# Graph attention with a mask: the mask taken on the scores in PSUM ahead of two exponentials, with the packing of the adjacency in front of both

## The chip, the cores and the metric

The kernel runs on one core of one Trainium2 chip. The metric is the device time of one execution in microseconds (us); several executions are timed and the median is quoted, and one further execution is recorded by the hardware profiler.

## What is computed

There are N = 8192 nodes with D = 256 features and a 0/1 adjacency matrix of 8192 x 8192 (about 0.2% ones and the diagonal). Cut to what matters:

```python
Qn = cos_normalize(x @ Wq.T)                    # (8192, 128)
Kn = cos_normalize(x @ Wk.T)
att = softmax(where(adj > 0, Kn @ Qn.T, -9e15), axis=1)
prop = att @ x
prop = m * prop + (1 - m) * x                   # m: the row has a neighbour
out = layernorm(x + 0.5 * prop + 0.5 * x)       # over the features
```

The scores are cosines, so that the exponential needs no maximum taken off: the kernel computes exp(score), makes it zero where there is no edge, and divides by the row's sum at the end.

## The kernel before

**Tiling.** The 8192 rows are worked in 16 blocks of 512 rows (`BLOCKS`, `ROWS`), and for each block the 8192 columns in 32 steps of 256 (`STEPS`, `STEP` = 2 tiles of 128 nodes). A step has: the scores, transposed, into PSUM (128 x 1024 fp32 in `sc`, two buffers), their exponential into `ex` (fp32, four slots, `EB` = 4), the mask on it, its split into a high half `ph` (fp16) and a low half `pl` = `ex` - `ph` (fp16), and the product of both halves with the node features `xc`, which adds up in `acc` over the 32 steps. There are 16 x 32 = 512 steps.

**TensorE** runs, per step n, `scores` (six matmuls of 512 columns, L699 to L701) and then the weighted sum of an earlier step (`weighted`, L732 and L733), three steps behind (`LAG`), so that the work of the other engines on a step has three steps of time. In the first block the lag is two (`LAG_0`).

**The first block does more.** Projections, norms and splits of Q, K and x for all nodes are computed in the 32 steps of block 0, each four steps ahead of its use (`AHEAD`). One iteration n of that loop has, in each engine's own queue, in this order:

- TensorE: `scores(n)`, half of `weighted_0(n-2)`, `project(n+4)` (L674, waits for `normed`, the normalisation of n+3), the other half, `transpose(n+3)` (L686).
- ScalarE: `split(n+2)` (L330, L334), `exps(n)` (L357), `high(n-1)` (L352), `pack` (L346), `square(n+4)` (L325), `x_high(n)` (L339).
- VectorE: `normalise(n+3)` (L446, waits for `rn_ready`), `split(n+2)` (L454, L456), `masks(n)` (L471), `low(n-1)` (L477), `sum_squares(n+4)` (L438 and L440, waits for `squared`), and in odd iterations `transpose_mask` (L462).
- GpSimd: `x_less(n)` (L294), `inverse_norm(n+4)` (L287, the power -1/2 of the sums, waits for `clamped`), `x_low(n)` (L300).

Each engine works its queue strictly in this order; semaphores tie the queues together. In iteration n = 1 ScalarE has two more `pack` behind `x_high`.

**The later blocks** repeat turns of eight steps (`TURN`). ScalarE per step: `exps(n)`, `high(n-1)`, `pack`. VectorE: `masks(n)`, `low(n-1)`, every second step `transpose_mask`. At the third step of a block (s = 2), behind those three, ScalarE copies the sums of the block before out of `acc` (`copy_acc`, L374; in block 1 `copy_acc_0`, L366), and the weighted product at s = 3, the first of the new block, waits for these copies (`acc_copied`), tile by tile. VectorE then does that block's layer norm in pieces at s = 3 to 7.

**The adjacency** comes as int32 by DMA in chunks of two steps (`load_adj`, on SyncE's queue, released by `adj_packed`), is made int8 by `pack` (Sign, on ScalarE) and turned in 32 x 32 blocks by `transpose_mask`. `masks(n)` needs the turned chunk (`mask_ready`) and the exponential (`exp_done`). SyncE also stores the K halves of each block (`k_split`) in block 0 and, before it loads chunks for block 1 beyond the first, waits for the last of these stores.

**Semaphores of the steps below:** `scores(n)` waits until the buffer of n-2 has been read (`exp_done`); `exps(n)` waits for `scores_ready` and for the slot of `ex` (`lo_done`); `high(n)` waits for `masked` and for the slot of `ph` (`av_done`); `low(n)` waits for `hi_done`; `weighted(n)` for `hi_done` and `lo_done`.

Of the kernel before, what the change touches and what calls it, by code (L numbers as in the profile page):

```python
# [7 lines left out]
ALU, ACT, AX = mybir.AluOpType, mybir.ActivationFunctionType, mybir.AxisListType  # L8


def adjacency_attention(nc, x, x_t, adj, w_t_q, w_t_k, out):
# [19 lines left out]
    STEP = 2  # L31
# [24 lines left out]
    with ctx:  # L56
        def sb(name, shape, dt):
            return ctx.enter_context(nc.sbuf_tensor(name, shape, dt))

        def sem(name):  # L60
            return ctx.enter_context(nc.semaphore(name))
# [17 lines left out]
        minus_half = sb("minus_half", [P, TB], FP32)  # L79
# [25 lines left out]
        sc = ctx.enter_context(nc.psum_tensor("sc", [P, 2, STEP, ROWS], FP32))  # L105
# [31 lines left out]
        adj_packed, mask_ready = sem("adj_packed"), sem("mask_ready")  # L137
        scores_ready, exp_done, masked = sem("scores_ready"), sem("exp_done"), sem("masked")
        hi_done, lo_done, av_done = sem("hi_done"), sem("lo_done"), sem("av_done")
# [26 lines left out]
        def wait(eng, s, value):  # L166
            if not isinstance(value, int) or value > 0:
                eng.wait_ge(s, value)
# [152 lines left out]
        def _(act):  # L321
            def square(h):
                act.wait_ge(projected, h + 1)
                wait(act, summed, h)
                nc.scalar.activation(sq, qk_p(h), ACT.Square).then_inc(squared, 1)  # L325
# [15 lines left out]
            def pack(n_c, slot, part):  # L341

                g = GROUPS // 2
                if part == 0:
                    wait(act, mask_ready, n_c - CHUNK_STEPS)
                nc.scalar.activation(packed[:, slot, g * part:g * (part + 1), :], raw[slot][:, g * part:g * (part + 1), :],  # L346
                                     ACT.Sign).then_inc(adj_packed, 1)

            def high(n, slot):
                wait(act, av_done, n - EB + 1)  # L350
                act.wait_ge(masked, n + 1)
                nc.scalar.copy(ph[:, slot, :], ex[:, slot, :]).then_inc(hi_done, 1)  # L352

            def exps(n, s):
                act.wait_ge(scores_ready, n + 1)
                wait(act, lo_done, n - EB + 1)
                nc.scalar.activation(ex[:, s % EB, :], sc[:, (s + 1) % 2].rearrange("p a n -> p (a n)"), ACT.Exp,  # L357
                                     scale=1.0 / SCALE ** 2).then_inc(exp_done, 1)

            def copy_acc_0():  # L360

# [25 lines left out]
            for n in range(STEPS):  # L387
                if n + 2 < STEPS:
                    split(n + 2)
                exps(n, n)  # L390
                if n > 0:
                    high(n - 1, (n - 1) % EB)
                if n > 1:
                    c = n // CHUNK_STEPS + 1
                    if n % CHUNK_STEPS == 0:
                        act.wait_ge(adj_loaded[c % 2], LOAD * (c // 2 + 1))
                    pack(CHUNK_STEPS * c, c % 2, n % CHUNK_STEPS)
                if n + AHEAD < STEPS:
                    square(n + AHEAD)
                x_high(n)  # L400
                if n == 1:

                    act.wait_ge(adj_loaded[1], LOAD)
                    for part in range(2):
                        pack(CHUNK_STEPS, 1, part)

            def turn(i, m0):
                n0 = STEPS * i + m0
                for s in range(TURN):
                    n = n0 + s  # L410
                    exps(n, s)
                    high(n - 1, (s - 1) % EB)
                    last = isinstance(n, int) and n >= TOTAL - CHUNK_STEPS
                    if not last:
                        c = s // CHUNK_STEPS + 1
                        if s % CHUNK_STEPS == 0:
                            act.wait_ge(adj_loaded[c % 2], (LOAD // 4) * (n0 + 4 * (c // 2 + 1)))
                        pack(n0 + CHUNK_STEPS * c, c % 2, s % CHUNK_STEPS)
                    if isinstance(m0, int) and m0 == 0 and s == LAG - 1:
                        if isinstance(i, int) and i == 1:  # L420
                            copy_acc_0()
                        else:
                            copy_acc(i - 1)
            turns(act, turn, last_apart=True)
            high(TOTAL - 1, (TOTAL - 1) % EB)
            act.wait_ge(x_loaded, LOAD * BLOCKS)
            act.wait_ge(y_free, LOAD * BLOCKS)
            for t in range(TB):
# [6 lines left out]
        def _(dve):  # L435
            def sum_squares(h):
                dve.wait_ge(squared, h + 1)
                nc.vector.reduce_sum(ss[:], sq.rearrange("p (a h) -> p a h", h=H), AX.X).then_inc(summed, 1)  # L438
                dve.wait_ge(summed, h + 1)
                nc.vector.tensor_scalar(ss_c[:], ss[:], NORM_MIN_SQ, SCALE ** -2, ALU.max, ALU.mult)\  # L440
                  .then_inc(clamped, 1)
# [23 lines left out]

            def masks(n, n_c, s):
                slot, pair = s // CHUNK_STEPS % 2, s % CHUNK_STEPS
                dve.wait_ge(exp_done, n + 1)
                dve.wait_ge(mask_ready, n_c + CHUNK_STEPS)
                both = ex[:, s % EB, :].rearrange("p (a n) -> p a n", a=STEP)  # L470
                nc.vector.scalar_tensor_tensor(  # L471
                    both, mask[:, slot, :, STEP * pair:STEP * (pair + 1)].rearrange("p n a -> p a n"), 0.0,
                    both, ALU.is_gt, ALU.mult).then_inc(masked, 1)

            def low(n, slot):
                dve.wait_ge(hi_done, n + 1)
                nc.vector.tensor_tensor(pl[:, slot, :], ex[:, slot, :], ph[:, slot, :], ALU.subtract)\  # L477
                  .then_inc(lo_done, 1)

# [180 lines left out]
        def _(pe):  # L660
# [29 lines left out]
            kk2 = kk[:].rearrange("p a n -> p (a n)")  # L690

            def scores(n, m0, s, k_off):
                wait(pe, exp_done, n - 1)
                for u in range(STEP):
                    at = P * (STEP * m0 + STEP * s + u)
                    q_hi, q_lo = qh[:, bass.ds(at, P)], ql[:, bass.ds(at, P)]
                    k_hi, k_lo = kk2[:, bass.ds(k_off, ROWS)], kk2[:, bass.ds(k_off + ROWS, ROWS)]
                    place = sc[:, (s + 1) % 2, u, :]
                    nc.tensor.matmul(place, q_hi, k_hi, start=True, stop=False)  # L699
                    nc.tensor.matmul(place, q_hi, k_lo, start=False, stop=False)  # L700
                    last = nc.tensor.matmul(place, q_lo, k_hi, start=False, stop=True)  # L701
                last.then_inc(scores_ready, 1)
# [138 lines left out]
```

## Time and profile before

| | |
|---|---|
| time before, median of 3 runs | 2097.39 us (2095.82 to 2097.72) |
| the profiled execution | 2096.97 us, its span 2095.2 us |
| TensorE busy | 2072.3 us, 99% |
| VectorE busy | 1568.2 us, 75% |
| ScalarE busy | 1577.9 us, 75% |
| GpSimd busy | 135.4 us, 6% |
| HBM traffic | 148 GB/s over the span |

Busy is the time in which an engine had an instruction in work; matmuls overlap in their pipeline, so a gap of a tenth of a microsecond on TensorE doesn't show in its busy share. The span runs from the first to the last instruction; 1.77 us of the profiled execution lie outside it. Line numbers (L471) are those of the kernel before.

### The profile page before, as it was taken

The numbers are of one execution on the slowest core, as the hardware profiler recorded it, in microseconds if no ns is written. First come the engines' busy times: TensorE is split into PE (matmuls) and PEld (weight loads), VectorE is DVE, ScalarE is ACT, GpSimd is POOL, SyncE is SP. The second block draws the span as 40 slices with busy tenths as digits, with TensorE's granted clock in tenths as the row PEclk, the third lists the DMA queues.
The fourth block names the chain that finished last, engine by engine and source line by source line (L and its number), as shares of the span: only waits on it lengthen the run. The fifth ranks groups of instructions, "written<-read, shape, count | busy, mean of one in ns | idle before, by whom it ended". The sixth has DMA issues, their size and how long they took to land.

```text
span 2095.2 us, 38809 instructions
## 1 busy us (share of the span) xinstructions
PE 2072.3 (99%) x12160; PEld 1212.9 (58%) x12160; DVE 1568.2 (75%) x1915; ACT 1577.9 (75%) x1727; POOL 135.4 (6%) x123
## 2 busy tenths in 40 slices
PE   7999999999999999999999999999999999999998
PEld 5777555555555555555555555555555555555676
DVE  6888877768686776867768686776868677686776
ACT  6777777777777777777777777777777777777775
POOL 4455000000000000000000000000000000000000
PEclk9999999999999999999999999999999999999999
DMA  9777866767667676766767666676766767676673
GB/s 191 196 187 186 167 140 131 166 136 156 134 142 156 131 163 138 156 131 140 160 126 165 140 150 136 140 162 130 158 140 133 156 136 163 131 156 140 137 151 65
DMA packets 557398, 310.16 MB, mean 148 GB/s; under 512 B 20272, under 2 KB 545584, under 8 KB 557360
## 3 DMA queue, kind: packets, MB, share of 16 engines
q1 hardware_dynamic: 556624, 309.15, 68.7%
q10 hardware_dynamic: 736, 0.52, 0.1%
q8 instruction: 21, 0.34, 0.1%
q14 instruction: 17, 0.14, 0.0%
HBM read 297.53 MB, written 12.06 MB: 148 GB/s over the span
## 4 chain that ended last, share of the span: by engine, by line
PE 97%; DMA 1%; DVE 1%; issue 0%; ACT 0%; SPq 0%; POOL 0%; POOLq 0%; DVEq 0%; ACTq 0%
PE acc L732 37%; PE acc L733 19%; PE sc L701 10%; PE sc L700 10%; PE sc L699 10%; PE acc L674 3%; PE acc L744 1%; PE acc L743 1%; PE acc L745 1%; PE acc L718 1%; PE acc L722 1%; PE acc L720 1%; PE acc L686 1%; DMA k_split<-acc_s 0%; DMA raw<-adj 0%
## 5 line engine op out<-in xcount | busy, mean ns | idle before, releaser
L732 PE MATMUL acc<-xc,ph 128*128 (+1 forms) x3584 | 1189.0, 379 | 1.9 <-ACT acc_s L366 1.9
L471 DVE SCALAR_TENSOR_TENSOR ex<-mask,ex 128x1024 f32<-128x1024 int8 x512 | 646.2, 1262 | 480.7 <-ACT ex L357 478.8
L733 PE MATMUL acc<-xc,pl 128*128 (+1 forms) x3584 | 976.9, 273 | 0.0
L357 ACT ACTIVATE ex<-sc 128x1024 f32<-128x1024 f32 x512 | 524.7, 1025 | 461.1 <-PE sc L701 460.1
L477 DVE TENSOR_TENSOR pl<-ex,ph 128x1024 f16<-128x1024 f32 x512 | 624.8, 1220 | 0.0
L732 PEld LDWEIGHTS acc<-xc,ph 128*128 128x128 f16 x3584 | 350.6, 98 | 425.5 <-issue 2.3
L346 ACT ACTIVATE packed<-raw 128x1024 int8<-128x1024 int32 x512 | 542.5, 1060 | 1.7 <-DMA raw<-adj 1.7
L352 ACT CAST ph<-ex 128x1024 f16<-128x1024 f32 x512 | 531.7, 1038 | 0.4 <-DVE ex L471 0.4
L733 PEld LDWEIGHTS acc<-xc,pl 128*128 128x128 f16 x3584 | 350.7, 98 | 87.8
L699 PE MATMUL sc<-kk,qh 128*128 (+1 forms) x1024 | 388.1, 379 | 0.0
L700 PE MATMUL sc<-kk,qh 128*128 (+1 forms) x1024 | 388.1, 379 | 0.0
L701 PE MATMUL sc<-kk,ql 128*128 (+1 forms) x1024 | 388.1, 379 | 0.0
L462 DVE STREAM_TRANSPOSE mask<-packed 128x512 int32<-128x512 int32 x256 | 180.1, 703 | 0.8 <-ACT packed L346 0.8
L701 PEld LDWEIGHTS sc<-kk,ql 128*128 (+1 forms) x1024 | 100.2, 98 | 120.8
L699 PEld LDWEIGHTS sc<-kk,qh 128*128 (+1 forms) x1024 | 100.2, 98 | 114.0 <-DVE kk L456 0.2
L313 POOL TENSOR_TENSOR rstd<-var_e,minus_half 128x4 f32<-128x4 f32 x15 | 28.9, 1928 | 1747.1 <-DVE var_e L534 1747.1
L700 PEld LDWEIGHTS sc<-kk,qh 128*128 (+1 forms) x1024 | 100.2, 98 | 66.3
L674 PE MATMUL acc<-w_t,xt 128*128 128x256 f32 x256 | 63.9, 394 | 9.1 <-DMA w_t<-w_t_k 5.5
L718 PE MATMUL acc<-xc,ph 128*128 128x256 f16 x256 | 69.8, 273 | 0.7 <-DVE pl L477 0.6
L744 PE MATMUL acc<-xc,ph 128*128 (+1 forms) x256 | 69.8, 273 | 0.0
L722 PE MATMUL acc<-xc,pl 128*128 128x256 f16 x256 | 69.8, 273 | 0.0
L745 PE MATMUL acc<-xc,pl 128*128 (+1 forms) x256 | 69.8, 273 | 0.0
(75 smaller groups left out, 789.2 us busy)
## 6 DMA issues: line engine op xcount, KB each, us to landing
raw<-adj SPq DMA_DIRECT2D x1024, 256.0 KB, 4.6
x_row<-x SPq DMA_DIRECT2D x96, 128.0 KB, 3.7
xt<-x_t SPq DMA_DIRECT2D x15, 512.0 KB, 5.9
out<-y SPq DMA_DIRECT2D x60, 128.0 KB, 3.9
y<-x SPq DMA_DIRECT2D x32, 128.0 KB, 2.7
k_split<-acc_s SPq DMA_DIRECT2D x14, 256.0 KB, 5.3
kk<-k_split SPq DMA_DIRECT2D x14, 256.0 KB, 4.2
xt<-x_t SPq DMA_DIRECT2D x2, 256.0 KB, 4.1
```

The lines of the kernel that those rows point to most:

```text
L346: nc.scalar.activation(packed[:, slot, g * part:g * (part + 1), :], raw[slot][:, g * part:g * (part + 1), :], ACT.Sign).then_inc(adj_packe ...
L352: nc.scalar.copy(ph[:, slot, :], ex[:, slot, :]).then_inc(hi_done, 1)
L357: nc.scalar.activation(ex[:, s % EB, :], sc[:, (s + 1) % 2].rearrange("p a n -> p (a n)"), ACT.Exp, scale=1.0 / SCALE ** 2).then_inc(exp_d ...
L462: nc.vector.transpose(mask[:, slot].rearrange("p r b -> p (r b)").bitcast(INT32), packed[:, slot].rearrange("p g w -> p (g w)").bitcast(IN ...
L471: nc.vector.scalar_tensor_tensor(both, mask[:, slot, :, STEP * pair:STEP * (pair + 1)].rearrange("p n a -> p a n"), 0.0, both, ALU.is_gt, ...
L477: nc.vector.tensor_tensor(pl[:, slot, :], ex[:, slot, :], ph[:, slot, :], ALU.subtract)\
L674: last = nc.tensor.matmul(qk_p(h)[:, 2 * H * j:2 * H * (j + 1)], xt[:, b % 2, d, at:at + P], w_t[:, d, :], start=(d == 0), stop=(d == DH - 1))
L699: nc.tensor.matmul(place, q_hi, k_hi, start=True, stop=False)
L700: nc.tensor.matmul(place, q_hi, k_lo, start=False, stop=False)
L701: last = nc.tensor.matmul(place, q_lo, k_hi, start=False, stop=True)
L732: nc.tensor.matmul(acc[:, t, :], ph[:, slot, cols], x_both, start=(first and u == 0), stop=False)
L733: last = nc.tensor.matmul(acc[:, t, 0:D], pl[:, slot, cols], x_hi_u, start=False, stop=(stop and u == STEP - 1))
```

## The change

The mask moves ahead of the exponential, and from SBUF to PSUM. `pack` now takes Sign(adj - 0.5), so that the mask holds +1 and -1. VectorE takes min(mask x 1e5, score) straight from PSUM into `ex`: the score where there is an edge, -1e5 elsewhere. ScalarE then runs the exponential twice on that: once into `ph` (fp16, in place of the cast of the masked exponential) and once into `ex`, in place (fp32). `masks(n)` waits for the scores, `exps(n)` for the mask, `low(n)` for the second exponential; `scores(n)` waits for the masks of n-2, where it waited for the exponentials. In ScalarE's queue `pack` moves in front of the two exponentials, and `high` is gone, so that `square` and `x_high` of the first block stand behind both exponentials of the same step, and `copy_acc` too.

```diff
@@ pack
                 nc.scalar.activation(packed[...], raw[slot][...],
-                                     ACT.Sign).then_inc(adj_packed, 1)
-
-            def high(n, slot):
+                                     ACT.Sign, bias=minus_half[:, 0:1]).then_inc(adj_packed, 1)
+
+            def exps(n, s):
+                slot = s % EB
+                act.wait_ge(masked, n + 1)
                 wait(act, av_done, n - EB + 1)
-                act.wait_ge(masked, n + 1)
-                nc.scalar.copy(ph[:, slot, :], ex[:, slot, :]).then_inc(hi_done, 1)
-
-            def exps(n, s):
-                act.wait_ge(scores_ready, n + 1)
-                wait(act, lo_done, n - EB + 1)
-                nc.scalar.activation(ex[:, s % EB, :], sc[:, (s + 1) % 2]..., ACT.Exp,
-                                     scale=1.0 / SCALE ** 2).then_inc(exp_done, 1)
+                nc.scalar.activation(ph[:, slot, :], ex[:, slot, :], ACT.Exp, scale=1.0 / SCALE ** 2).then_inc(hi_done, 1)
+                nc.scalar.activation(ex[:, slot, :], ex[:, slot, :], ACT.Exp, scale=1.0 / SCALE ** 2).then_inc(exp_done, 1)
@@ block 0, ScalarE
                     split(n + 2)
-                exps(n, n)
-                if n > 0:
-                    high(n - 1, (n - 1) % EB)
                 if n > 1:
                     ...
                     pack(CHUNK_STEPS * c, c % 2, n % CHUNK_STEPS)
+                exps(n, n)
                 if n + AHEAD < STEPS:
                     square(n + AHEAD)
@@ later blocks, ScalarE
                     n = n0 + s
-                    exps(n, s)
-                    high(n - 1, (s - 1) % EB)
                     ...
                         pack(n0 + CHUNK_STEPS * c, c % 2, s % CHUNK_STEPS)
+                    exps(n, s)
                     if isinstance(m0, int) and m0 == 0 and s == LAG - 1:
@@ VectorE
             def masks(n, n_c, s):
-                dve.wait_ge(exp_done, n + 1)
+                dve.wait_ge(scores_ready, n + 1)
                 dve.wait_ge(mask_ready, n_c + CHUNK_STEPS)
-                both = ex[:, s % EB, :].rearrange("p (a n) -> p a n", a=STEP)
+                wait(dve, lo_done, n - EB + 1)
                 nc.vector.scalar_tensor_tensor(
-                    both, mask[...], 0.0,
-                    both, ALU.is_gt, ALU.mult).then_inc(masked, 1)
+                    ex[:, s % EB, :]..., mask[...], FAR,
+                    sc[:, (s + 1) % 2], ALU.mult, ALU.min).then_inc(masked, 1)
             def low(n, slot):
-                dve.wait_ge(hi_done, n + 1)
+                dve.wait_ge(exp_done, n + 1)
@@ TensorE
             def scores(n, m0, s, k_off):
-                wait(pe, exp_done, n - 1)
+                wait(pe, masked, n - 1)
```

## Rows read from the trace of the kernel before

**Rows 1.** The page, busy time of each engine, its share of the span, instructions

```profile
PE 2072.3 (99%) x12160; PEld 1212.9 (58%) x12160; DVE 1568.2 (75%) x1915; ACT 1577.9 (75%) x1727; POOL 135.4 (6%) x123
```

**Rows 2.** Three stretches: window, length, busy PE, PEld, DVE, ACT, POOL, clock, DMA

```profile
10.00:20.00 10.00, 7.07 (x37) 4.85 (x36) 6.40 (x16) 5.62 (x11) 3.13 (x4) 1.00 1.14 209
...
38.27:193.81 155.54, 155.48 (x1051) 120.09 (x1049) 135.18 (x189) 116.87 (x176) 78.15 (x76) 1.00 0.75 187
222.00:2062.00 1840.00, 1840.00 (x10590) 1035.88 (x10588) 1366.46 (x1615) 1402.23 (x1474) 28.92 (x15) 1.00 0.69 145
```

**Rows 3.** Timeline of VectorE in block 0: start, duration, engine, line [idle before <-releaser]

```profile
56.94 0.69 DVE L446 TENSOR_TENSOR acc_s<-acc,rn 128x512 f32<-128x512 f32 x1 [0.47 <-POOL rn L287]
...
58.21 1.90 DVE L471 SCALAR_TENSOR_TENSOR ex<-mask,ex 128x1024 f32<-128x1024 int8 x1
...
61.17 0.67 DVE L438 TENSOR_REDUCE ss<-acc_s 128x4 f32<-128x512 f32 x1
...
63.16 0.69 DVE L446 TENSOR_TENSOR acc_s<-acc,rn 128x512 f32<-128x512 f32 x1 [1.12 <-POOL rn L287]
```

**Rows 4.** Timeline of GpSimd in the same stretch

```profile
56.87 1.16 POOL L300 TENSOR_TENSOR xc<-x_row,xc 128x510 f16<-128x510 f32 x1
57.99 1.04 POOL L294 TENSOR_TENSOR y<-y 128x510 f32<-128x510 f32 x1
62.12 1.01 POOL L287 TENSOR_TENSOR rn<-ss_c,minus_half 128x4 f32<-128x4 f32 x1 [3.09 <-DVE ss_c L440]
```

**Rows 5.** Timeline of ScalarE in the same stretch

```profile
57.52 1.04 ACT L352 CAST ph<-ex 128x1024 f16<-128x1024 f32 x1
58.45 1.06 ACT L346 ACTIVATE packed<-raw 128x1024 int8<-128x1024 int32 x1
```

**Rows 6.** Timeline, the first square on ScalarE and the sum behind it on VectorE

```profile
9.07 0.60 ACT L325 ACTIVATE acc_s<-acc 128x512 f32<-128x512 f32 x1 [6.04 <-PE acc L674]
...
9.70 0.69 DVE L438 TENSOR_REDUCE ss<-acc_s 128x4 f32<-128x512 f32 x1 [9.70 <-ACT acc_s L325]
```

**Rows 7.** Lines L446 and L471: durations in ns, min/median/max, over the whole span

```profile
L446 DVE TENSOR_TENSOR acc_s<-acc,rn x32: 652/691/693, 11.8 to 193.8; 128x512 f32<-128x512 f32 x32
...
L471 DVE SCALAR_TENSOR_TENSOR ex<-mask,ex x512: 1203/1225/2004, 22.2 to 2077.5; 128x1024 f32<-128x1024 int8 x171
```

**Rows 8.** Groups by line and form: busy us, mean ns of one, idle before

```profile
L515 DVE SCALAR_TENSOR_TENSOR y<-acc_s,r_half,y 128x255 f32<-128x255 f32 x60 | 24.4, 468 | 0.0
...
L615 DVE SCALAR_TENSOR_TENSOR y<-acc,r_half,y 128x255 f32<-128x255 f32 x4 | 1.9, 483 | 0.4 <-ACT y L430 0.3
L430 ACT ACTIVATE y<-x_row,x_fac 128x256 f32<-128x256 f32 x4 | 1.9, 504 | 6.8 <-DVE x_fac L606 6.8
```

**Rows 9.** Timeline at the end: the last mask on VectorE, the cast behind it

```profile
2077.47 1.22 DVE L471 SCALAR_TENSOR_TENSOR ex<-mask,ex 128x1024 f32<-128x1024 int8 x1 [1.56 <-ACT ex L357]
...
2078.78 1.04 ACT L352 CAST ph<-ex 128x1024 f16<-128x1024 f32 x1 [0.41 <-DVE ex L471]
```

**Rows 10.** Timeline of VectorE at the start of block 0

```profile
20.95 0.69 DVE L446 TENSOR_TENSOR acc_s<-acc,rn 128x512 f32<-128x512 f32 x1 [0.49 <-POOL rn L287]
...
25.35 0.69 DVE L446 TENSOR_TENSOR acc_s<-acc,rn 128x512 f32<-128x512 f32 x1 [1.12 <-POOL rn L287]
...
31.30 0.71 DVE L462 STREAM_TRANSPOSE mask<-packed 128x512 int32<-128x512 int32 x1 [0.85 <-ACT packed L346]
```

**Rows 11.** Timeline at the turn from block 0 to block 1

```profile
209.18 0.38 PE L699 MATMUL sc<-kk,qh 128*128 128x512 f16 x1
...
219.96 1.06 ACT L346 ACTIVATE packed<-raw 128x1024 int8<-128x1024 int32 x1 [1.72 <-DMA raw<-adj]
```

**Rows 12.** Timeline at the start of block 2: ScalarE, and TensorE's weight load

```profile
342.66 1.02 ACT L357 ACTIVATE ex<-sc 128x1024 f32<-128x1024 f32 x1 [0.98 <-PE sc L701]
...
345.47 2.04 ACT L374 COPY acc_s<-acc 128x512 f32<-128x512 f32 x4
...
346.10 0.10 PEld L732 LDWEIGHTS acc<-xc,ph 128*128 128x128 f16 x1 [0.16 <-ACT acc_s L374]
```

More of the change, by code:

```diff
@@ L44, in adjacency_attention @@
     SCALE = 16.0
+    FAR = 1e5
     NORM_MIN_SQ = 1e-4 ** 2
@@ L346, in pack @@
                 nc.scalar.activation(packed[:, slot, g * part:g * (part + 1), :], raw[slot][:, g * part:g * (part + 1), :],
-                                     ACT.Sign).then_inc(adj_packed, 1)
-            def high(n, slot):
+                                     ACT.Sign, bias=minus_half[:, 0:1]).then_inc(adj_packed, 1)
+            def exps(n, s):
+                slot = s % EB
+                act.wait_ge(masked, n + 1)
                 wait(act, av_done, n - EB + 1)
-                act.wait_ge(masked, n + 1)
-                nc.scalar.copy(ph[:, slot, :], ex[:, slot, :]).then_inc(hi_done, 1)
-            def exps(n, s):
-                act.wait_ge(scores_ready, n + 1)
-                wait(act, lo_done, n - EB + 1)
-                nc.scalar.activation(ex[:, s % EB, :], sc[:, (s + 1) % 2].rearrange("p a n -> p (a n)"), ACT.Exp,
-                                     scale=1.0 / SCALE ** 2).then_inc(exp_done, 1)
+                nc.scalar.activation(ph[:, slot, :], ex[:, slot, :], ACT.Exp, scale=1.0 / SCALE ** 2).then_inc(hi_done, 1)
+                nc.scalar.activation(ex[:, slot, :], ex[:, slot, :], ACT.Exp, scale=1.0 / SCALE ** 2).then_inc(exp_done, 1)
             def copy_acc_0():
@@ L424, in _ @@
             turns(act, turn, last_apart=True)
-            high(TOTAL - 1, (TOTAL - 1) % EB)
             act.wait_ge(x_loaded, LOAD * BLOCKS)
@@ L467, in masks, with low @@
                 slot, pair = s // CHUNK_STEPS % 2, s % CHUNK_STEPS
-                dve.wait_ge(exp_done, n + 1)
-                dve.wait_ge(mask_ready, n_c + CHUNK_STEPS)
-                both = ex[:, s % EB, :].rearrange("p (a n) -> p a n", a=STEP)
-                nc.vector.scalar_tensor_tensor(
-                    both, mask[:, slot, :, STEP * pair:STEP * (pair + 1)].rearrange("p n a -> p a n"), 0.0,
-                    both, ALU.is_gt, ALU.mult).then_inc(masked, 1)
-            def low(n, slot):
-                dve.wait_ge(hi_done, n + 1)
+                dve.wait_ge(scores_ready, n + 1)
+                dve.wait_ge(mask_ready, n_c + CHUNK_STEPS)
+                wait(dve, lo_done, n - EB + 1)
+                nc.vector.scalar_tensor_tensor(
+                    ex[:, s % EB, :].rearrange("p (a n) -> p a n", a=STEP),
+                    mask[:, slot, :, STEP * pair:STEP * (pair + 1)].rearrange("p n a -> p a n"), FAR,
+                    sc[:, (s + 1) % 2], ALU.mult, ALU.min).then_inc(masked, 1)
+            def low(n, slot):
+                dve.wait_ge(exp_done, n + 1)
                 nc.vector.tensor_tensor(pl[:, slot, :], ex[:, slot, :], ph[:, slot, :], ALU.subtract)\
```

## The prediction, made before the result was known

> **What bounds the kernel now.** I read the page first, for the busy shares: TensorE is busy for 99% of the span, VectorE and ScalarE for 75% each [rows 1]. So an edit on VectorE or ScalarE costs or gains something only where TensorE comes to wait. The chain of waits runs along TensorE nearly throughout, and the question is where it would stop doing so. The busy times of stretches show two regimes. In blocks 1 to 15 TensorE is busy for 1840.00 of 1840.00 us, VectorE for 1366 and ScalarE for 1402 [rows 2]: some 3.9 us per step (480 steps in about 1870 us), of which ScalarE has 3.0 filled. In block 0 the rhythm is 155.54 us for 25 iterations = 6.22 us, VectorE 135.18 us full [rows 2].
>
> The timelines of block 0 show that its TensorE rhythm has a rival already. VectorE's normalisation starts at 56.94 and again at 63.16, both times released by GpSimd, 6.22 apart [rows 3]. Between them lies a ring: normalise and split (1.27 us, to the mask's start at 58.21), mask, low, sum of squares (61.17), GpSimd's power (62.12), normalise. ScalarE isn't in that ring: its square is done before VectorE asks for it, because the exponential that VectorE waits for stands at the head of ScalarE's iteration, and VectorE spends 3 us on mask and low meanwhile.
>
> **The change, part by part.**
>
> *Steady steps (blocks 1 to 15).* ScalarE's work per step is as before: cast and exponential (1.04 [rows 5] and 1.02 [rows 12]) become two exponentials of the same size from SBUF; I take 1.04 for each, the cast's, which reads the same tile. The pack gets a bias per partition. The nearest row is the scaled copy of L430, 504 ns for 256 elements; square and cast without such an operand give (1040 - 600)/512 = 0.86 ns per element, hence 380 ns for 256 [rows 5, 6, 8]. So about 0.1 us per pack, 0 at the least; ScalarE goes from 3.0 to 3.1 of 3.9 us. No gain is possible here, as TensorE has no gap.
>
> The mask now reads PSUM. The same instruction with one operand from PSUM took 483 ns against 468 from SBUF [rows 8], so I take 1.225 [rows 7] + 0.015 = 1.24 us. The bounds: 1.20 (the shortest there is) and 1.90 (as beside GpSimd [rows 3]). VectorE stays at 74%. The chain of a step is mask 1.24, two exponentials about 1.97, low 1.2, with hand-overs and a wait for the next mask ahead of low: under 7 us, where three steps give 11.7. The new wait of `scores(n)` on the mask of n-2 has two steps, 7.8 us, for a mask of 1.24. Both cost nothing; if the cover went, each us late would be paid 480 times.
>
> *Block 0, the main term.* The mask of n needs nothing from ScalarE any more, but both exponentials of n need that mask, and `square(n+4)` stands behind both in ScalarE's queue. `sum_squares(n+4)` on VectorE waits for it, GpSimd's power for that, `normalise(n+4)` for that, and `masks(n+1)` stands behind that in VectorE's queue. So ScalarE is now inside the ring:
> - normalise and split to the mask's start: 58.21 - 56.94 = 1.27 [rows 3];
> - mask 1.24 and the hand-over to ScalarE, 2078.78 - (2077.47 + 1.22) = 0.09 [rows 9]: 1.33;
> - first exponential to second, and second to square, 58.45 - 57.52 = 0.93 each, the pace of back-to-back instructions [rows 5]: 1.86, take 1.87;
> - square to the sum on VectorE: 9.70 - 9.07 = 0.63 [rows 6];
> - sum, clamp, GpSimd: 62.12 - 61.17 = 0.95 [rows 3, 4];
> - power to the next normalise: 63.16 - 62.12 = 1.04 [rows 3, 4].
>
> The sum is 7.09 us against 6.22. Low (1.2) and the turning of the mask (0.7) hide in VectorE's waits for the square and the power; pack and `split` on ScalarE hide while it waits for the mask. TensorE has 6.22 of work and waits 0.87 at `project(n+4)`, which needs the normalisation that opens the iteration, so nothing lets TensorE run ahead. From the normalisation at 38.27 to that at 193.81 are 25 iterations: 25 x 0.87 = 21.7.
>
> Ahead of them: iteration 0 began at 20.95 and ended at 25.35; with the ring, 20.95 + 7.09 = 28.04, +2.7. In iteration 1 the turning of the mask waited for two packs, to 31.30 [rows 10]; these stand behind square and `x_high`. Now square starts at 28.04 + 1.27 + 1.33 + 1.87 = 32.5, the packs (0.5 and 0.5 later) end at 35.5, the turning at 36.2, where VectorE reached its next normalisation at 31.9: +4.3. Iteration 2 is 7.09 where it took 6.34: +0.75. Together 5.05. From the last rhythmic normalisation on, TensorE's lag stays: **block 0 costs 26.8 us**.
>
> Here a rule and a row meet. Before, the mask that starts at 58.21 takes 1.90, and it overlaps GpSimd's op of 57.99 to 59.03 [rows 3, 4]; elsewhere its median is 1.225, its maximum 2.0, while L446, which has one operand in PSUM, runs from 56.94 beside GpSimd's op of 56.87 and is never over 693 ns [rows 4, 7]. I therefore give the new mask 1.24 there too. The Trainium skill (SBUF — State Buffer, section "SBUF: two separate sides") says that VectorE and GpSimd share one pair of ports under an exclusive lock, which a VectorE op takes in a two-port mode or with two SBUF inputs; by that rule, with which the trace agrees, the new mask with one SBUF input is free of it, and the sum is as above; without it the ring would have the second rival's 7.8 us.
>
> *The turn to block 1.* Before, the pack at 219.96 waited 1.72 us for a load [rows 11]; the load hangs on SyncE's queue behind the last K store, so it keeps its distance from the last split, and moves by about 26.4. The pack comes 10.78 after the first scores of the block (209.18); the copy began 0.97 behind it and TensorE's first weighted product 1.5 behind it. Now two exponentials stand between pack and copy: 1.87 more, and 0.1 for the pack, less about 0.4 because the load hangs on VectorE's split, which moves a little less than TensorE. I take **+1.7**; 0 if the quieter DMA queues bring the load earlier, 2.0 at most.
>
> *The starts of blocks 2 to 15.* At s = 2 the copies stood behind exponential, high and pack, and began 345.47 - 342.66 = 2.81 after the scores. Now: mask and hand-over 1.33, exponentials 0.93 + 0.96: 3.22, 0.41 later. Before, the first weight load waited 0.16 us for the first copy (346.10), which cost nothing yet, as the matmul came on time at 346.27. At 346.51 and 0.17 behind it that matmul comes 0.4 late. Between 0.3 and 0.4; I take 0.37, 14 times: **+5.2**. Later copies follow every 0.48 us, tiles every 0.65, so only the first is late.
>
> *The end.* The last low was ready about 0.5 before TensorE asked; the chain behind the last scores is exp, mask, high, low before, and mask, exp, exp, low now, of the same length. Nothing.
>
> *Sum.* 26.8 + 1.7 + 5.2 = 33.7. The profiled execution took 2096.97 (span 2095.2 and 1.77 around it), 0.4 under the median of 2097.39. 2096.97 + 33.7 = 2130.7; I say 2131, 1.6% slower.
>
> **The rivals.** Within 0.2% (4 us) a measurement of this kernel can't tell a change from none.
>
> 1. *The forecast*, 2131, 0.74; its own range is 2122 to 2140 (ring 6.9 to 7.3, that is 5 us down or 6 up; small terms 2 to 4).
> 2. *The mask is held up by GpSimd in PSUM form too.* GpSimd's ops would end about 2.15 after normalise, and the mask 1.08 behind that, as in rows 3 and 4 (60.11 - 59.03): 0.72 per iteration over 28 iterations, +20: 2151. For it speaks only that the old mask was held; against it the 693 ns of L446. 0.11.
> 3. *Block 0 is hidden.* If the square somehow came before VectorE needs it, only the block starts pay: 2096.97 + 6.9 = 2104. The order of the queue speaks against it. 0.07.
> 4. *Not slower.* In block 0 the old mask lost 0.65 to GpSimd. If the ring of VectorE and GpSimd, not TensorE, set the 6.22, the shorter mask frees it. TensorE's own gap per iteration is about 0.06, so at best 28 x 0.06 = 1.7, and 1.9 if the load at block 1 comes in time, which needs the two exponentials to stay out of the ring: 2093.4. It decides from a square done less than 2.1 us behind the mask. 0.05.
> 5. *A drop of TensorE's clock.* TensorE would idle 0.87 of 7.09 us in block 0. Before, the granted clock stood at 1.00 (2.4 GHz) over the stretch from 10 to 20 us with TensorE busy for 7.07 of it [rows 2]. If it fell to 1.2 GHz, block 0 would double its TensorE part: far over 2200. 0.03, with table loads between Sign and Exp, which before share one load.
>
> **How the numbers follow.** 0.74 around 2131, 0.11 at 2151, 0.07 at 2104, 0.05 at 2093, 0.03 far above. To hold 8 in 10 the range takes the forecast and the second rival: 2114 to 2152. Slower by over 0.2%: 0.91 (1, 2, 5 and half of 3); within 0.2%: 0.06; faster: 0.03.
>
> **What would show it.** In the profile after: normalisations (L446's successor) 7.1 us apart in block 0, each released by GpSimd; the sum of squares waiting for ScalarE's square each time, about 1.4 us; TensorE idle some 25 us in all before the first scores of block 1, at `project`; the mask at 1.24 us there, not 1.9; the first weighted product of each later block waiting for the copy, 14 times 0.4. If the distance is 7.8 with masks of 1.9, it is rival 2; if it stays 6.2, I have misread ScalarE's queue. In the middle of a block nothing must change: if TensorE idles there, the step's chain is longer than I think and the forecast is far too low.

## The result and the profile after

| | before | after |
|---|---|---|
| median | 2097.05 us (4 runs, 2095.82 to 2097.72) | 2131.18 us (4 runs, 2130.24 to 2131.58) |
| ratio | 1 | 1.0162 (95%: 1.0149 to 1.0174) |
| profiled execution, span | 2096.97, 2095.2 us | 2130.24, 2128.4 us |

The changed kernel is 1.6% slower. (The median before counts one run more than the one that the forecast started from.) Lines have moved: the normalisation L446 is L443, the mask L471 is L468, the sum L438 is L435, the square L325 is L327, the power L287 is L289, the projection L674 is L672, the weighted product L732 is L730, the pack L346 is L349. The exponentials are L357 (into `ph`) and L358 (in place).

The page, busy times and the chain of work by engine:

```profile
PE 2081.4 (98%) x12160; PEld 1214.5 (57%) x12160; DVE 1552.3 (73%) x1915; ACT 1637.0 (77%) x1727; POOL 120.1 (6%) x123
...
PE 86%; DVE 5%; issue 4%; ACT 3%; POOL 2%; DMA 0%; ACTq 0%; SPq 0%; DVEq 0%; POOLq 0%
```

Against [rows 1], ScalarE gained 59 us of work, and that is not where 33 us of span went: the chain now leaves TensorE for VectorE, ScalarE and GpSimd in 10% of the span. Where, the stretches tell (columns as in [rows 2]):

```profile
44.01:220.10 176.09, 157.86 (x1052) 120.32 (x1051) 120.22 (x188) 114.69 (x176) 78.02 (x76) 1.00 0.64 164
...
255.00:2098.00 1843.00, 1841.76 (x10590) 1034.76 (x10588) 1366.76 (x1610) 1460.93 (x1472) 15.12 (x15) 1.00 0.68 145
```

The first stretch holds the 25 iterations of block 0 that [rows 2] shows in 155.54 us. TensorE's busy time there is nearly the old one (157.86 against 155.48) and the stretch is 20.6 us longer. In the second, blocks 1 to 15, TensorE has 1.2 us idle in 1843, although ScalarE is busy for 79% of the time and not 76%. Since a busy TensorE can hide short gaps, the starts of the masks tell more: from step 64, the first of block 2, to step 504, near the end, there are 1717.71 us (364.49 to 2082.20) where there were 1714.05 (336.01 to 2050.06). This stretch holds the starts of 14 blocks, and an experiment below shows that all of the 3.7 us is theirs. One iteration of block 0 on VectorE, then ScalarE, then GpSimd:

```profile
51.06 0.69 DVE L443 TENSOR_TENSOR acc_s<-acc,rn 128x512 f32<-128x512 f32 x1 [0.47 <-POOL rn L289]
...
52.33 1.21 DVE L468 SCALAR_TENSOR_TENSOR ex<-mask,sc 128x1024 f32<-128x1024 int8 x1
...
56.09 0.69 DVE L435 TENSOR_REDUCE ss<-acc_s 128x4 f32<-128x512 f32 x1 [1.42 <-ACT acc_s L327]
...
58.10 0.69 DVE L443 TENSOR_TENSOR acc_s<-acc,rn 128x512 f32<-128x512 f32 x1 [1.12 <-POOL rn L289]
```

```profile
53.57 1.06 ACT L357 ACTIVATE ph<-ex 128x1024 f16<-128x1024 f32 x1 [2.46 <-DVE ex L468]
54.54 1.04 ACT L358 ACTIVATE ex<-ex 128x1024 f32<-128x1024 f32 x1
55.48 0.58 ACT L327 ACTIVATE acc_s<-acc 128x512 f32<-128x512 f32 x1
```

```profile
52.10 1.04 POOL L296 TENSOR_TENSOR x_row<-x_row 128x510 f32<-128x510 f32 x1
57.06 1.01 POOL L289 TENSOR_TENSOR rn<-ss_c,minus_half 128x4 f32<-128x4 f32 x1 [3.92 <-DVE ss_c L437]
```

The normalisations stand 58.10 - 51.06 = 7.04 us apart. Follow the starts around the ring: normalisation 51.06, mask 52.33 (1.27), first exponential 53.57 (1.24), square 55.48 (1.91), sum 56.09 (0.61), power 57.06 (0.97), normalisation 58.10 (1.04). Each is released by the one before it, or stands behind it in its queue; the sum waits 1.42 us for the square, and TensorE waits for the normalisation. The waits of TensorE in block 0 (us in total, times, longest):

```profile
PE acc L672 <- DVE acc_s L443: 18.2, 25, 0.7
```

The mask begins beside a GpSimd operation (52.10 to 53.14) and takes 1.21 us; over the whole span it is never slower than 1223 ns, where [rows 7] had 2004:

```profile
L468 DVE SCALAR_TENSOR_TENSOR ex<-mask,sc x512: 1202/1220/1223, 22.7 to 2109.6; 128x1024 f32<-128x1024 int8 x171
```

**The turn to block 1**, ScalarE and then TensorE, and TensorE of the kernel before at the same place:

```profile
246.11 1.15 ACT L349 ACTIVATE packed<-raw,minus_half 128x1024 int8<-128x1024 int32 x1 [2.33 <-DMA raw<-adj]
...
249.06 1.05 ACT L366 COPY acc_s<-acc 128x512 f32<-128x512 f32 x2
```

```profile
249.77 0.58 PE L730 MATMUL acc<-xc,ph 128*128 128x512 f16 x1 [3.73 <-ACT acc_s L366]
...
250.36 0.63 PE L730 MATMUL acc<-xc,ph 128*128 128x512 f16 x1
...
251.00 0.63 PE L730 MATMUL acc<-xc,ph 128*128 128x512 f16 x1
```

```profile
221.64 0.38 PE L732 MATMUL acc<-xc,ph 128*128 128x512 f16 x1 [1.87 <-ACT acc_s L366]
...
221.96 0.38 PE L732 MATMUL acc<-xc,ph 128*128 128x512 f16 x1
```

The pack waits for its load, both exponentials stand behind it and the copy behind them, so the first weighted product of block 1 waits 3.73 us where it waited 1.87. After that wait the products with `ph` come 0.64 us apart (251.00 - 250.36) where they came 0.32 apart. Two stretches with a low clock (eighth figure) show why, one here and one in iteration 1, behind a wait of 4.82 us at the projection:

```profile
249.70:253.00 3.30, 3.23 (x11) 1.51 (x12) 1.96 (x7) 3.30 (x5) 0.00 (x0) 0.55 0.13 29
...
30.00:35.00 5.00, 5.00 (x17) 3.48 (x16) 2.92 (x4) 3.92 (x5) 0.85 (x2) 0.58 0.59 132
```

**The start of block 2**: the mask, the copy, and TensorE's first weight load and matmul behind it, to be held against [rows 12]:

```profile
372.19 1.22 DVE L468 SCALAR_TENSOR_TENSOR ex<-mask,sc 128x1024 f32<-128x1024 int8 x1 [0.92 <-PE sc L699]
```

```profile
375.44 1.05 ACT L374 COPY acc_s<-acc 128x512 f32<-128x512 f32 x2
```

```profile
376.06 0.10 PEld L730 LDWEIGHTS acc<-xc,ph 128*128 128x128 f16 x1 [0.59 <-ACT acc_s L374]
```

```profile
376.06 0.39 PE L730 MATMUL acc<-xc,ph 128*128 128x512 f16 x1
```

From the mask, which the scores release, to the copy it is 3.25 us. Before it was 2.81 from the exponential, which they released then. The weight load waits 0.59 (0.16 before). Before, it began at 346.10 and its matmul, on time, at 346.27; now both begin at 376.06. So 0.17 us of the copy's delay of 0.44 were slack, and about 0.27 reached TensorE.

**The sum against the difference of the spans, 33.2 us:**

| term | forecast | measured | read from |
|---|---|---|---|
| iteration 0 begins later | 0 | 0.5 | normalisation 20.95, now 21.41 |
| iterations 0 to 2 | 5.05 | 5.3 | normalisation 38.27, now 44.01, less 0.46 |
| 25 iterations | 21.7 | 20.6 | 220.16 - 44.01 = 176.15 against 155.54 |
| tail of block 0 | 0 | -0.1 | first scores of block 1: 209.18, now 235.45 |
| turn to block 1 | 1.7 | 3.3 | what the scores of step s = 2 of block 2 release: 342.66, now 372.19 (+29.53), less +26.27 |
| starts of blocks 2 to 15 | 5.2 | 3.7 | the rest |
| sum | 33.7 | 33.2 | |

### The profile page after: what moved, and what is told of

Same layout as the page of the kernel before. It is cut to its first block, busy times and chain, and to the rows that moved or that the text cites. A ratio compares the mean times of both kernels' runs of the same rounds, so it can differ in the third digit from the quotient of the medians.

```text
span 2128.4 us, 38415 instructions
## 1 busy us (share of the span) xinstructions
PE 2081.4 (98%) x12160; PEld 1214.5 (57%) x12160; DVE 1552.3 (73%) x1915; ACT 1637.0 (77%) x1727; POOL 120.1 (6%) x123
## 4 chain that ended last, share of the span: by engine, by line
PE 86%; DVE 5%; issue 4%; ACT 3%; POOL 2%; DMA 0%; ACTq 0%; SPq 0%; DVEq 0%; POOLq 0%
PE acc L730 35%; PE acc L731 18%; PE sc L699 9%; PE sc L698 9%; PE sc L697 9%; DVE ex L468 2%; ACT ex L358 2%; POOL rn L289 1%; PE acc L741 1%; PE acc L743 1%; PE acc L742 1%; DVE ss L435 1%; ACT acc_s L327 1%; DVE ql L451 1%; DVE acc_s L453 0%
## 5 line engine op out<-in xcount | busy, mean ns | idle before, releaser
L730 PE MATMUL acc<-xc,ph 128*128 (+1 forms) x3584 | 1190.5, 379 | 5.0 <-ACT acc_s L366 3.7
L731 PE MATMUL acc<-xc,pl 128*128 (+1 forms) x3584 | 977.5, 273 | 0.0
L468 DVE SCALAR_TENSOR_TENSOR ex<-mask,sc 128x1024 f32<-128x1024 int8 x512 | 624.2, 1219 | 478.2 <-PE sc L699 477.9
L357 ACT ACTIVATE ph<-ex 128x1024 f16<-128x1024 f32 x512 | 541.0, 1057 | 459.9 <-DVE ex L468 459.9
L730 PEld LDWEIGHTS acc<-xc,ph 128*128 128x128 f16 x3584 | 350.9, 98 | 433.7 <-ACT acc_s L374 7.6
L349 ACT ACTIVATE packed<-raw,minus_half 128x1024 int8<-128x1024 int32 x512 | 582.1, 1137 | 4.5 <-DMA raw<-adj 4.5
L358 ACT ACTIVATE ex<-ex 128x1024 f32<-128x1024 f32 x512 | 533.2, 1041 | 0.0
L315 POOL TENSOR_TENSOR rstd<-var_e,minus_half 128x4 f32<-128x4 f32 x15 | 15.1, 1008 | 1763.7 <-DVE var_e L532 1763.7
L672 PE MATMUL acc<-w_t,xt 128*128 128x256 f32 x256 | 66.5, 406 | 29.8 <-DVE acc_s L443 24.1
L672 PEld LDWEIGHTS acc<-w_t,xt 128*128 128x128 f32 x256 | 48.9, 200 | 43.0 <-issue 31.1
L741 PE MATMUL acc<-xc,ph 128*128 (+1 forms) x256 | 69.8, 273 | 0.0
L742 PE MATMUL acc<-xc,ph 128*128 (+1 forms) x256 | 69.8, 273 | 0.0
```

The costliest lines, as they stand in the source:

```text
L357: nc.scalar.activation(ph[:, slot, :], ex[:, slot, :], ACT.Exp, scale=1.0 / SCALE ** 2).then_inc(hi_done, 1)
L358: nc.scalar.activation(ex[:, slot, :], ex[:, slot, :], ACT.Exp, scale=1.0 / SCALE ** 2).then_inc(exp_done, 1)
L468: nc.vector.scalar_tensor_tensor(ex[:, s % EB, :].rearrange("p (a n) -> p a n", a=STEP), mask[:, slot, :, STEP * pair:STEP * (pair + 1)].r ...
L672: last = nc.tensor.matmul(qk_p(h)[:, 2 * H * j:2 * H * (j + 1)], xt[:, b % 2, d, at:at + P], w_t[:, d, :], start=(d == 0), stop=(d == DH - 1))
L730: nc.tensor.matmul(acc[:, t, :], ph[:, slot, cols], x_both, start=(first and u == 0), stop=False)
L731: last = nc.tensor.matmul(acc[:, t, 0:D], pl[:, slot, cols], x_hi_u, start=False, stop=(stop and u == STEP - 1))
```

## The experiments

Each kernel is compared with the kernel before on the same chip; ratios are to that. The theory was that ScalarE's queue, which holds the square behind both exponentials, sets the rhythm of 7.04 us, and that the rest is lost where `copy_acc` stands behind them. The rivals: the length of the operations themselves, the load at the turn, or TensorE's clock.

### The square in front of the exponentials

```diff
@@ block 0, ScalarE, the changed kernel
-                exps(n, n)
                 if n + AHEAD < STEPS:
                     square(n + AHEAD)
+                exps(n, n)
                 x_high(n)
```

> The changed kernel with one swap in block 0: square(n+4) ahead of the two exponentials of n. Theory (the ring through ScalarE's queue): the square no longer waits for the mask, so the ring falls from 7.05 to 1.27 + 1.13 + 1.14 + 0.95 + 1.04 = 5.5 us and TensorE sets the rhythm again at 6.2. Of the 26.3 us that block 0 grew by, all but the 0.5 us of a later start come back; the turn to block 1 and the block starts keep their price. About 2131.2 - 25.5 = 2106 us, 2103 to 2108; VectorE's sum of squares waits for ScalarE no more. If the rhythm comes to 6.16 instead of 6.22, TensorE alone had not set the rhythm before the change, and it is 2104. Rival (the second exponential, the PSUM mask or the pack in front cost the time themselves, wherever the square stands): 2131 as it is, rhythm 7.05.

Measured: 2105.09 us, ratio 1.0042 (1.0028 to 1.0057), as expected in time; the rhythm is neither of the two that were expected. VectorE, then ScalarE:

```profile
46.49 0.69 DVE L443 TENSOR_TENSOR acc_s<-acc,rn 128x512 f32<-128x512 f32 x1 [0.47 <-POOL rn L289]
...
52.57 0.69 DVE L443 TENSOR_TENSOR acc_s<-acc,rn 128x512 f32<-128x512 f32 x1 [1.12 <-POOL rn L289]
```

```profile
49.93 0.60 ACT L327 ACTIVATE acc_s<-acc 128x512 f32<-128x512 f32 x1 [1.49 <-PE acc L672]
50.42 1.05 ACT L357 ACTIVATE ph<-ex 128x1024 f16<-128x1024 f32 x1
51.37 1.05 ACT L358 ACTIVATE ex<-ex 128x1024 f32<-128x1024 f32 x1
```

The rhythm is 6.08 us. All operations have their old length and only one has moved: the order of the queue was the cause. It is also below the 6.22 of the kernel before, which the sum had taken for TensorE's work. Here the square is released by TensorE's projection, and between 100 and 160 us neither TensorE nor its weight loads wait for anything. 6.08 is therefore TensorE's own work per iteration. The wait at the turn (3.78 us) stayed.

### The square between the exponentials, and the pack behind them

```diff
@@ block 0, ScalarE, the changed kernel; one edit per kernel
-    exps(n, n); square(n + AHEAD)
+    first exponential; square(n + AHEAD); second exponential
...
-    pack(...); exps(n, n)
+    exps(n, n); pack(...)
```

> The changed kernel with the square of block 0 between the two exponentials instead of behind both. Theory: the ring is a sum, and one exponential's pace (0.95) less brings it to 6.10 us, just under TensorE's 6.22, so TensorE sets the rhythm again: 2107 us, 2104 to 2110, the first two iterations each 0.9 longer than with the square in front. Rival (the price hangs on the number of exponentials ahead in ScalarE's queue in another way, for instance on ScalarE's own load): between 2107 and 2131, about 2119 if half comes back.

> The changed kernel with the pack of block 0 behind the two exponentials, where it stood before the change, and thus in front of the square. Theory: the pack enters the ring with its 1.05: 7.05 + 1.05 = 8.1 us per iteration, 26 iterations more by 1.05, 2131.2 + 27 = 2158 us, 2154 to 2162. Rival (the pack in front delays the exponentials and part of the loss is its doing): 2131 or less.

Both came out as expected. Measured, between: 2105.28 us, ratio 1.0043 (1.0026 to 1.0060). ScalarE and VectorE:

```profile
50.69 1.06 ACT L357 ACTIVATE ph<-ex 128x1024 f16<-128x1024 f32 x1 [1.51 <-DVE ex L468]
51.65 0.58 ACT L327 ACTIVATE acc_s<-acc 128x512 f32<-128x512 f32 x1
```

```profile
48.17 0.69 DVE L443 TENSOR_TENSOR acc_s<-acc,rn 128x512 f32<-128x512 f32 x1 [0.47 <-POOL rn L289]
...
52.26 0.69 DVE L435 TENSOR_REDUCE ss<-acc_s 128x4 f32<-128x512 f32 x1 [0.47 <-ACT acc_s L327]
...
54.27 0.69 DVE L443 TENSOR_TENSOR acc_s<-acc,rn 128x512 f32<-128x512 f32 x1 [1.12 <-POOL rn L289]
```

With one exponential out of the ring (0.94) it is 7.04 - 0.94 = 6.10, and 6.10 was measured. Measured, pack behind: 2160.26 us, ratio 1.0307 (1.0289 to 1.0324). ScalarE:

```profile
54.69 1.06 ACT L357 ACTIVATE ph<-ex 128x1024 f16<-128x1024 f32 x1 [3.50 <-DVE ex L468]
55.66 1.04 ACT L358 ACTIVATE ex<-ex 128x1024 f32<-128x1024 f32 x1
56.60 1.13 ACT L349 ACTIVATE packed<-raw,minus_half 128x1024 int8<-128x1024 int32 x1
57.64 0.57 ACT L327 ACTIVATE acc_s<-acc 128x512 f32<-128x512 f32 x1
```

The pack, now inside the ring, adds its 57.64 - 56.60 = 1.04 us to every iteration (rhythm 8.08). So the same instruction costs 1.04 us or nothing by its place in the queue, and packing in front of the exponentials, which the change does, saved some 29 us against packing behind them.

### The copies ahead of the second exponential

```diff
@@ later blocks, ScalarE, s = 2, the changed kernel
-    pack(...); exps(n, s); copy_acc(i - 1)
+    pack(...); first exponential; copy_acc(i - 1); second exponential
@@ the same in block 1
-    pack(...); exps(n, s); copy_acc_0()
+    first exponential; copy_acc_0(); second exponential; pack(...)
```

> The changed kernel with block 0 untouched, but at s = 2 of each later block the copies of the sums stand between the two exponentials, and in block 1 the pack, which waits for a late load, behind all of them. Theory: the first weighted product waits no more for the copy in 14 blocks (0.27 each, 3.8 us) nor in block 1 (3.7 us), and the stretch at half clock behind that wait goes (1.4 us): 2131.2 - 8.9 = 2122 us, 2120 to 2125; granted clock 1.00 in the turn to block 1. Rival (the load itself is late and moves the wait to the next chunk, or the clock falls for another reason): 2126 to 2128.

Measured: 2120.47 us, ratio 1.0116 (1.0099 to 1.0133), as expected. The turn as a stretch, of the changed kernel and then of this one, and ScalarE at the turn:

```profile
240.00:255.00 15.00, 11.27 (x66) 6.58 (x64) 9.15 (x14) 11.76 (x13) 0.00 (x0) 0.89 0.93 180
```

```profile
240.00:255.00 15.00, 14.92 (x93) 8.85 (x92) 13.18 (x21) 14.18 (x16) 0.00 (x0) 1.00 1.01 194
```

```profile
243.36 1.06 ACT L357 ACTIVATE ph<-ex 128x1024 f16<-128x1024 f32 x1 [0.67 <-DVE ex L476]
244.33 1.05 ACT L368 COPY acc_s<-acc 128x512 f32<-128x512 f32 x2
```

The wait is gone and the clock stays at 1.00: the low clock came with the wait. (The kernels with the square in front, between, and the pack behind kept waits of 3.78, 3.54 and 4.04 us at this place, and the low clock with them.) The profiled span is 9.8 us shorter. 1.1 of it is block 0, which began that much earlier; 5.0 is the turn (372.19 against 366.07 at the scores before block 2's copies, less the 1.1), nearly the 3.73 of wait and 1.4 for the low clock (the table's 3.3 less the 1.9 by which the wait had grown); 3.7 is left for the starts of the later blocks, the term of the table above. From the mask of step 64 to that of step 504 there are now 1714.04 us (358.37 to 2072.41), where the kernel before had 1714.05 and the changed one 1717.71. With the starts mended, the steady steps cost what they did before.

### The kernel before: what set its 6.22 us

Two edits that shorten a wait, alone and together:

```diff
@@ block 0, VectorE, the kernel before
-    low(n - 1, ...); sum_squares(n + AHEAD)
+    sum_squares(n + AHEAD); low(n - 1, ...)
@@ block 1, ScalarE, s = 2, the kernel before
-    high(n - 1, ...); pack(...); copy_acc_0()
+    high(n - 1, ...); copy_acc_0(); pack(...)
```

> The kernel before with one swap in VectorE's queue of block 0: sum_squares(n+4) ahead of low(n-1). Theory: in the kernel before, the ring of VectorE and GpSimd (6.22 us, with the mask held up by GpSimd) set the rhythm of block 0, not TensorE, whose own work is 6.08 as seen with the square in front; the swap takes low out of the ring (about 5.5 us left), so the rhythm becomes 6.08: 25 times 0.14 less, 3.5 us, 0.17% faster than before. Rival (TensorE sets 6.22, and 6.08 came from something else in the changed kernel): the same as before within 0.05%.

> The kernel before with, in block 1 alone, the copy of the first block's sums ahead of the pack that waits for the late load. Theory: the 1.9 us for which TensorE waited there go: 0.09% faster than before. Rival (the late load moves the wait to the next chunk's mask): the same.

> The kernel before with both edits, the sum of squares ahead of low in block 0 and the copy ahead of the pack in block 1. Theory: 3.5 + 1.9 = 5.4 us less, 0.26% faster than before; the gains add up, as both are waits of TensorE at different places. Rival: one of them alone shows.

Measured: sum first 2100.81 us, ratio 1.0022 (1.0013 to 1.0032); copy first 2094.68 us, ratio 0.9993 (0.9984 to 1.0002); both 2099.60 us, ratio 1.0018 (1.0009 to 1.0027). The copy first came out near what was expected; the sum first missed, slower where faster was expected, and both together with it. VectorE and GpSimd with the sum first:

```profile
54.81 1.22 DVE L477 TENSOR_TENSOR pl<-ex,ph 128x1024 f16<-128x1024 f32 x1
...
56.93 0.69 DVE L446 TENSOR_TENSOR acc_s<-acc,rn 128x512 f32<-128x512 f32 x1 [0.28 <-POOL rn L287]
...
58.20 1.90 DVE L471 SCALAR_TENSOR_TENSOR ex<-mask,ex 128x1024 f32<-128x1024 int8 x1
...
60.40 0.69 DVE L438 TENSOR_REDUCE ss<-acc_s 128x4 f32<-128x512 f32 x1 [0.30 <-ACT acc_s L325]
```

```profile
54.98 1.91 POOL L287 TENSOR_TENSOR rn<-ss_c,minus_half 128x4 f32<-128x4 f32 x1 [2.35 <-DVE ss_c L440]
```

Low, which reads two tiles from SBUF, now runs beside GpSimd's power, and the power takes 1.91 us instead of 1.01. Low's 1.2 us have left the ring, but this 0.9 and the sum's 0.30 of waiting for the square have come in, and a little more at the hand-overs; the rhythm became 6.39. The copy first took the wait at the turn away (TensorE starts the product at 219.69 without one), worth about 1.5 us, within the uncertainty.

The other way to free the old mask is to move GpSimd's operation out from beside it:

```diff
@@ block 0, GpSimd, the kernel before
-    x_less(n); inverse_norm(n + AHEAD); x_low(n)
+    pool.wait_ge(lo_done, n); x_less(n + 1)
+    inverse_norm(n + AHEAD); x_low(n)
```

The first kernel has this from n = 1 on, the second also the copy ahead of the pack in block 1. The third has it from n = 4 on, the fourth that and the copy ahead of the pack.

> The kernel before with one move in GpSimd's queue of block 0: x_less(n+1) waits until VectorE's low(n-1) is done and runs ahead of inverse_norm(n+4), so that no GpSimd op overlaps an op of VectorE with two inputs from SBUF. Theory: the mask falls from 1.90 to 1.22 us, the ring of VectorE and GpSimd from 6.22 to about 5.75, and TensorE, with 6.08 of its own, sets the rhythm: 25 times 0.14 = 3.5 us, 0.17% faster than before. Rival (TensorE needs 6.22 in the form of before, and 6.08 belongs to the changed kernel): rhythm 6.22 and the same time, although the mask takes 1.22.

> The kernel before with the move of x_less and the copy of block 1 ahead of the waiting pack. Theory: 3.5 and 1.5 add up, 5 us, 0.24% faster than before, level with the repaired form of the changed kernel (0.25%), which would show that the repaired kernel's gain is from these two waits and not from the new form of the mask in the steady blocks. Rival (the new mask form gains by itself): 0.1% or more behind the repaired kernel.

> As the kernel before with the late x_less, but only from iteration 4 on, so that GpSimd doesn't stand in front of a load of x in the first iterations. Theory: the start is that of before, the rhythm 6.08: 24 times 0.14 = 3.3 us, 0.16% faster than before. Rival (the late x_less costs at other places too, or the clock falls at the start for another reason): the same as before, as the move from iteration 1 on.

> The same with the copy of block 1 ahead of the waiting pack. Theory: 3.3 + 1.5 = 4.8 us, 0.23% faster than before, level with the repaired form of the changed kernel (0.25%). Rival (the new mask form gains by itself): 0.1% or more behind it.

| | median, us | ratio (95%) |
|---|---|---|
| late from n = 1 | 2097.74 | 1.0003 (0.9994 to 1.0012) |
| with the copy first | 2095.77 | 0.9992 (0.9983 to 1.0001) |
| late from n = 4 | 2093.26 | 0.9986 (0.9977 to 0.9995) |
| with the copy first | 2091.23 | 0.9977 (0.9968 to 0.9986) |

The first two missed (0.17% and 0.24% less time were expected), the last two came out as expected.

VectorE and GpSimd of the third:

```profile
105.09 0.69 DVE L451 TENSOR_TENSOR acc_s<-acc,rn 128x512 f32<-128x512 f32 x1 [0.47 <-POOL rn L287]
...
106.55 1.23 DVE L476 SCALAR_TENSOR_TENSOR ex<-mask,ex 128x1024 f32<-128x1024 int8 x1
...
111.17 0.69 DVE L451 TENSOR_TENSOR acc_s<-acc,rn 128x512 f32<-128x512 f32 x1 [1.12 <-POOL rn L287]
```

```profile
108.99 1.04 POOL L294 TENSOR_TENSOR y<-y 128x510 f32<-128x510 f32 x1 [2.81 <-DVE pl L482]
```

The same mask from SBUF takes 1.23 us once GpSimd is still, and the rhythm is 6.08. So the kernel before was bound in block 0 by the ring of VectorE and GpSimd, 0.14 us per iteration above TensorE's work. The first kernel had this rhythm too but lost the gain at the start, where GpSimd stood 5.7 us at a load of x and iteration 1 took 9.77 us (6.58 in the kernel before):

```profile
POOL y L294 <- DMA y<-x: 5.7, 1, 5.7
```

In the profile of the second, with the same move, this wait was 3.6 us and iteration 1 took 7.87, so the price at the start is not a fixed one.

### The change repaired

The square in front of the exponentials, the copies between them as above, and in iteration 1 the two extra `pack` ahead of the square:

```diff
@@ block 0, ScalarE, the changed kernel
-    pack(...); exps(n, n); square(n + AHEAD); x_high(n); the two pack of n == 1
+    pack(...); the two pack of n == 1; square(n + AHEAD); exps(n, n); x_high(n)
@@ later blocks, ScalarE, s = 2: as in the kernel with the copies ahead
```

> The changed kernel with the square of block 0 ahead of the exponentials, the copies at the block starts between the two exponentials, the pack of block 1's third step behind them, and the two packs of iteration 1 moved into the time in which ScalarE waits for the mask. Theory: from the square-first kernel, which stood 0.42% above before (8.9 us), 9.3 us go with the block starts and the turn to block 1, and up to 2 with the packs: from level with before to 0.1% faster. Rival (the mask form itself costs time in the steady blocks): stays 0.2% or more above before.

Measured: 2091.04 us, ratio 0.9975 (0.9966 to 0.9984), the lowest ratio here and 1.8% below the changed kernel's. From level to 0.1% faster was expected, so it gained more: iterations 1 and 2 took 6.14 and 5.74 us where the kernel with the square in front had 8.66 and 6.98, 3.8 us for the two packs where up to 2 had been expected. Some later iterations, above 6.08, gave 0.8 of it back.

The kernel before with GpSimd's operation moved and the copy first has the ratio 0.9977. The masks of steps 64 and 504 give the steady blocks:

| kernel | step 64 | step 504 | between |
|---|---|---|---|
| before | 336.01 | 2050.06 | 1714.05 |
| before, GpSimd late from n = 4, copy first | 330.09 | 2044.14 | 1714.05 |
| changed | 364.49 | 2082.20 | 1717.71 |
| changed, repaired | 328.97 | 2043.02 | 1714.05 |

The new form of the mask is worth nothing in the steady blocks; what either gains over the kernel before is in block 0 and at the turn.

## Why the prediction was right, and which steps missed

The forecast of 2131 us and its cause held: [rows 3 to 6] gave the terms of a ring that did not exist yet, 7.09 us against 7.04 measured. Its links missed by less than 0.1 us each and partly cancelled: mask and hand-over 1.33 forecast, 1.24 measured; two exponentials 1.87 and 1.91.

*Steady steps.* "Both cost nothing" held: with the block starts mended, 440 steps took 1714.04 us against 1714.05. The pack took 1137 ns on average against 1060, 0.08 us more where 0.1 was forecast. The Trainium skill (ScalarE: Activation LUTs, "What ACT_TABLE_LOAD costs") gives about 93 ns for each pointer operand of one value per partition; the trace, with 77 ns, is near it.

*The mask.* 1.21 us beside a running GpSimd operation, so the second rival fell. The Trainium skill (SBUF — State Buffer, "SBUF: two separate sides") lets VectorE and GpSimd exclude each other where VectorE has two SBUF inputs and GpSimd reads SBUF. The runs agree in both directions: the mask from SBUF took 1.90 us beside GpSimd, the mask from PSUM 1.21, and the power took 1.91 beside low.

*Step that failed: "TensorE has 6.22 of work".* It has 6.08. The 6.22 was the ring of VectorE and GpSimd, as the fourth rival had it, whose gap of 0.06 per iteration was 0.14. The sum was safe only because it was taken against the measured 6.22. The fourth rival fell all the same, since the square did not come in time; with the square in front, and the turn mended, its result (2093 forecast, 2091 measured) is what the repaired kernel does. The third rival (2104) fell for the reason it was given, the order of the queue. With the square in front the time is 2105, but that number agrees in part by luck: against the kernel before, the rhythm gives 3.5 us back, iterations 1 and 2 cost 2.7, and the turn and the starts 7.0 where the rival had 6.9; the profiled execution, 2102.74, was the fastest of five. The page's 155.48 us busy of 155.54 hid the gap, since matmuls overlap (the Trainium skill, Trainium Kernel Development and Optimization, "Performance Expectations", calls matmul busy time a bad metric of how close a kernel is to its roofline, for that reason; here it was one for the bound of a stretch too). It shows in the weight loads ahead of the projection, in the kernel before; "issue" is idle time for which the profile names no releaser:

```profile
57.74 0.30 PEld L674 LDWEIGHTS acc<-w_t,xt 128*128 128x128 f32 x2 [0.16 <-issue]
```

Nine such pauses add up to 1.4 us between 100 and 160 us, 0.15 each; in the kernels with a rhythm of 6.08 there is none of them.

*The turn* was mis-sized: 3.3 for 1.7, above its own bound of 2.0. The wait grew by 1.9; the other 1.4 is TensorE at 1.2 GHz behind it, a term that the sum did not have. *The starts* were mis-sized the other way, 3.7 for 5.2 or 0.26 a block for 0.37. The copy came 0.44 later, near the 0.41 forecast. The step that failed is "At 346.51 and 0.17 behind it that matmul comes 0.4 late": the 0.17 between weight load and matmul was slack, since both now begin at 376.06. The two errors nearly cancelled, with the rhythm's 1.1 too much and the late beginning's 0.5: the total is closer than its parts.

*The clock* (rival 5) was put in the wrong place. A rhythm in which TensorE waits 0.73 of 7.04 us kept 1.00, so "far over 2200" never came near; behind single waits of 3.7 and 4.8 us it was low for a few microseconds, which no rival had. ScalarE's table loads, which that rival also named, stayed at one.

## What to carry to other kernels

Before an instruction moves ahead of or behind another, follow who waits for what stands behind it in the same queue, and add up starts around the loop that closes: here one square behind two exponentials cost 21 us, though no engine had become full. Read the bound of a stretch from pauses ahead of weight loads and from who releases the repeating instruction, not from a matmul busy share of 100%. When an operation is moved away from a neighbour that held it up, look at what now stands beside that neighbour.

## What the runs showed of the hardware

TensorE's granted clock fell to its lower level (1.2 GHz) behind single waits, and for a few microseconds: 0.55 over the 3.3 us behind one of 3.73 us, 0.58 in the 5 us behind one of 4.82 us. The first cost 1.4 us, or more than a third of the wait itself; removing the wait removed it. The length of the wait alone does not settle it. The kernel before and the one with only the copy first have the same block 0, and in both TensorE waits 2.17 us ahead of the projection of iteration 1. Behind it the clock read 1.00 in the profile of the one and 0.62 in that of the other:

```profile
28.00:32.00 4.00, 3.35 (x23) 2.00 (x21) 3.12 (x6) 3.81 (x7) 1.47 (x2) 1.00 1.10 209
```

```profile
28.00:32.00 4.00, 4.00 (x17) 2.43 (x16) 2.66 (x4) 2.90 (x4) 1.23 (x2) 0.62 0.37 85
```

There iteration 1 took 7.25 us and iteration 2 5.50, against 6.58 and 6.34, so that nothing of it was left by iteration 3.

The mask cost the same from PSUM (1.22 us) as from SBUF with GpSimd still (1.23 us). A GpSimd operation on 128 x 4 elements took 1.91 us and not 1.01 beside a VectorE instruction with two inputs from SBUF.

What stays open: the normalisation that opens iteration 0 began between 20.25 and 21.62 us in the profiles, with loads that no edit had touched, and why is not shown; so a difference of two spans below about 1.4 us says nothing of an edit. What decides whether a wait of 2.17 us is followed by a low clock is not shown either.
